# A graph network in five rounds: more source buffers, a quotient in PSUM, and a new order of work

## The diff under test

- Dense steps: round 2 gets 97 of them instead of 86, and round 3 the 11 fewer. In round 0 their parts are called in another order.
- Round 1: the quotient's intermediates are in a PSUM pair of banks (UP) and no longer in SBUF; ScalarE squares one row at a time and sums it with `accum_out`, where VectorE had a reduction; the factor `dinv` is folded into the root's argument; relu, exponential and the product with them are made one chunk ahead; ScalarE writes the rows out after the squares.
- Round 3: HOP3 has three buffers, ScalarE scales the own rows one chunk ahead, the dense steps stand at other places of the loops, and the second operand's load is issued earlier on the queue.
- Round 4: the sources have eight buffers (V4: the four of before and four halves of the dense buffers DX), so the scatter of a chunk comes seven chunks behind its gather and not three; M4 lies in two dense buffers DY. GpSimd gathers the seam's sums after the scatter of chunk 21, with three scatters of chunks left.
- DSQ has three buffers, and the variance of the last, short dense block is computed four steps later.

```diff
     table, at = {}, 0
-    plan = [(0, [1] * (NCH - 1) + [0], 5), (1, [0] * NCH, 6), (2, spread(86, NCH - 2) + [0, 0], 6)]
+    plan = [(0, [1] * (NCH - 1) + [0], 5), (1, [0] * NCH, 6), (2, spread(97, NCH - 2) + [0, 0], 6)]
     left = TICKS - at_most(plan) - 6
...
         DY = [sb(f"DY{k}", [P, DC, D]) for k in range(3)]
-        DSQ = [sb(f"DSQ{k}", [P, G, D]) for k in range(2)]
+
+        V4 = V + [t[:, k:k + C, :] for t in DX for k in (0, C)]
+        DSQ = [sb(f"DSQ{k}", [P, G, D]) for k in range(3)]
         DXT = [sb(f"DXT{k}", [D + 1, DC * P]) for k in range(2)]
...
 
-        space = sb("space", [P, 11072])
+        space = sb("space", [P, 10520])
         place = [0]
...
         MM = [carve(C, D) for k in range(2)]
-        LZ, GZ, U2, U3, SQ1 = (carve(C, D) for _ in range(5))
+        LZ, GZ, SQ1 = (carve(C, D) for _ in range(3))
 
         MO = [carve(C, D, again=k == 0) for k in range(2)]
-        HOP, HOP3 = ([carve(C, D) for k in range(2)] for _ in range(2))
+        HOP, HOP3 = [carve(C, D) for k in range(2)], [carve(C, D) for k in range(3)]
         SQ3 = carve(C, D)
...
         XB = [carve(C, D) for k in range(2)]
-        M4 = [carve(C, W4) for k in range(2)]
+        M4 = [t[:, :, :].rearrange("p t d -> p (t d)")[:, 0:C * W4].rearrange("p (t d) -> p t d", d=W4) for t in DY[0:2]]
         XA = [carve(C, D) for k in range(2)]
...
 
-        bank = [ctx.enter_context(nc.psum_tensor(f"bank{i}", [P, 512], F32)) for i in range(8)]
+        bank = [ctx.enter_context(nc.psum_tensor(f"bank{i}", [P, 512], F32)) for i in range(6)]
+        pair = ctx.enter_context(nc.psum_tensor("pair", [P, 1024], F32))
+        bank += [pair[:, 0:512], pair[:, 512:1024]]
+
+        UP = pair[:, 0:C * D].rearrange("p (t d) -> p t d", d=D)
         psT = [bank[0], bank[1]]
...
 
-        gv = Ring(sems("gv", 4), {r: real for r in ROUNDS})
+        gv = Ring(sems("gv", 4), {r: real for r in ROUNDS[:4]})
+        g4 = Ring(sems("g4", len(V4)), {4: real})
         gx = Ring(sems("gx", 4), {0: wide_of})
...
                 for n in range(NCH + lag):
+                    if r == 3:
+                        load_second(n + 3)
                     store_sums(r, n)
...
                         load_own(r, n - lag + 4)
-                        if r == 3:
-                            load_second(n - lag + 3)
                     for i in TICK[r, n] if has(n) else ():
...
                         after(pool, run, r, n - 4)
-                    if r == 4 and has(n - 4):
-                        pool.wait_ge(turned, turns.no[4, n - 4, "v", len(groups(real(n - 4))) - 1] + 1)
-                    gather(V[gv.slot(r, n)], row_i, first_col(r, n), real(n), table[r], gv, r, n)
-                    if r == 4 and n == 3:
-                        for k in range(3):
-                            pool.wait_ge(d_stored[k], 16 * len(range(k, ND, 3)))
-                    if r == 4 and has(n - 3):
-                        scatter(n - 3)
-                if r == 4:
-                    scatter(LAST - 2)
-                ends(r)
-            scatter(LAST - 1)
-            scatter(LAST)
+                    if r < 4:
+                        gather(V[gv.slot(r, n)], row_i, first_col(r, n), real(n), table[r], gv, r, n)
+                        continue
+                    ahead = len(V4)
+                    if n == 4:
+                        pool.wait_ge(d_turned, UNITS)
+                        pool.wait_ge(d_arg, ND)
+                    if has(n - ahead):
+                        pool.wait_ge(turned, turns.no[4, n - ahead, "v", len(groups(real(n - ahead))) - 1] + 1)
+                    gather(V4[g4.slot(4, n)], row_i, first_col(4, n), real(n), table[4], g4, 4, n)
+                    if n == ahead - 1:
+                        dense_stored(pool)
+                    if has(n - ahead + 1):
+                        scatter(n - ahead + 1)
+                if r < 4:
+                    ends(r)
+            for n in range(LAST - len(V4) + 2, LAST - 2):
+                scatter(n)
+            ends(4)
+            for n in range(LAST - 2, NCH):
+                scatter(n)
 
...
                     landed(act, ring, r, n - 4)
-                    lo, by = (2 * C if r == 0 else 0), (row_s.by if r == 1 else row_s.root)
+                    lo, by = (2 * C if r == 0 else 0), row_s.root
                     for j in range(wide_of(n)):
...
                         if r in (1, 3):
-                            row = psX[b][j // G][:, j % G * D:(j % G + 1) * D] if r == 1 else HOP3[b][:, j, :]
+                            row = psX[b][j // G][:, j % G * D:(j % G + 1) * D] if r == 1 else HOP3[n % 3][:, j, :]
                             last = act.activation(to, row, ACT.Copy, scale=scale)
...
                     dense_roots(i)
+                for i in second:
+                    dense_stds(i)
+                for i in ticks:
                     dense_scaled(i)
...
 
-            for n in range(NCH + 2):
-                b = n % 2
-                if has(n):
+            def exponents(n):
+                if has(n):
+                    b = n % 2
                     landed(act, gv, 1, n)
...
                     me.send(act.activation(MS[b][:, 0:real(n), D:2 * D], MM[b][:, 0:real(n), :], ACT.Exp), ex, 1, n)
-                if has(n - 1):
-                    evacuate(1, n - 1, "am", wide_of(n - 1))
-                normalise(1, n - 2)
-                if has(n - 1):
-                    for h, at, m in groups(wide_of(n - 1)):
-                        after(act, z_made, 1, n - 1, h)
-                        last = act.activation(SQ1[:, at:at + m, :], by_rows(psX[1 - b][h], m), ACT.Square)
-                    me.send(last, squared, 1, n - 1)
+
+            exponents(0)
+            for n in range(NCH + 2):
+                b, p = n % 2, n - 1
+                if has(p):
+                    evacuate(1, p, "am", wide_of(p))
+                exponents(n + 1)
                 if has(n):
...
                     after(act, run, 1, n)
-                    after(act, am, 1, n - 1)
+                    after(act, am, 1, p)
                     me.mark(act.activation(LZ[:, 0:w, :], AG[1][b][:, 0:w, D:2 * D], ACT.Ln))
...
                     me.send(act.activation(GZ[:, 0:w, :], LZ[:, 0:w, :], ACT.Exp, scale=-1.0), z_guess, 1, n)
-                row_root(1, n - 1)
+                if has(p):
+                    after(act, arg, 1, p - 1)
+                    for h, at, m in groups(wide_of(p)):
+                        after(act, z_made, 1, p, h)
+                        for k in range(m):
+                            last = act.activation(SQ1[:, at + k, :], psX[1 - b][h][:, k * D:(k + 1) * D], ACT.Square,
+                                                  scale=float(D) ** -0.5, accum_out=row_s.t[:, 5, at + k:at + k + 1])
+                    me.send(last, squared, 1, p)
+                normalise(1, n - 2)
+                row_root(1, p)
             for i in TICK[1, "end"]:
...
                     me.send(last, scaled, 3, n)
+
+            own_first(0)
+            for n in range(NCH + 2):
+                ticks = list(TICK[3, n]) if has(n) else []
                 normalise(3, n - 2)
...
                     after(act, arg, 3, n - 2)
-                    me.send(act.activation(SQ3[:, 0:w, :], HOP3[1 - n % 2][:, 0:w, :], ACT.Square), squared, 3, n - 1)
+                    me.send(act.activation(SQ3[:, 0:w, :], HOP3[(n - 1) % 3][:, 0:w, :], ACT.Square), squared, 3, n - 1)
+                own_first(n + 1)
+                dense(ticks[:1])
                 row_root(3, n - 1)
-                dense(TICK[3, n] if has(n) else ())
+                dense(ticks[1:])
             dense(TICK[3, "end"])
...
                     after(act, score, 4, n)
+                    if n == 0:
+                        dense_stored(act)
                     after(act, run, 4, n - 2)
...
                 then(dve.tensor_reduce(row_s.t[:, 5, 0:w], values[:, 0:w, :], AX, ALU.add))
-                if eps is None:
-                    me.send(dve.tensor_scalar(row_s.arg[:, 0:w], row_s.t[:, 5, 0:w], 1.0 / D, EPS, ALU.mult, ALU.add), arg, r, n)
-                else:
-                    me.send(dve.scalar_tensor_tensor(out=row_s.arg[:, 0:w], in0=row_s.t[:, 5, 0:w], scalar=1.0 / D,
-                                                     in1=eps, op0=ALU.mult, op1=ALU.add), arg, r, n)
+                me.send(dve.scalar_tensor_tensor(out=row_s.arg[:, 0:w], in0=row_s.t[:, 5, 0:w], scalar=1.0 / D,
+                                                 in1=eps, op0=ALU.mult, op1=ALU.add), arg, r, n)
 
...
 
-            for n in range(NCH + 1):
-                b = n % 2
-                if has(n):
-                    m, w, at = real(n), wide_of(n), first_col(1, n)
+            def weighted(n):
+                if has(n):
+                    b, m = n % 2, real(n)
                     after(dve, ex, 1, n)
...
```

(107 more changed lines are left out.)

## The program it belongs to

```python
x = _layernorm(x + _L0_gnn_ref(x, edge_index, L0_gnn_W, L0_gnn_b))   # mean over a node's edges of x[src] @ W + b
x = _layernorm(x + _L1_gnn_ref(x, src, dst, L1_gnn_W, L1_gnn_b))
x = _layernorm(x + _L2_gnn_ref(x, edge_index))                        # two hops
x = _layernorm(x + _L3_gnn_ref(x, edge_index, edge_attr_96, ...))
...
def _L1_gnn_ref(feat, src, dst, W, b):
    m = jax.nn.relu(feat[src]) + EPS
    logits = BETA * m
    seg_max = jax.ops.segment_max(logits, dst, num_segments=N)
    ex = jnp.exp(logits - seg_max[dst])
    denom = jax.ops.segment_sum(ex, dst, num_segments=N)
    a = ex / denom[dst]
    msg = jax.ops.segment_sum(a * m, dst, num_segments=N)
    return (feat + msg) @ W + b
...
def _L2_gnn_ref(x, edge_index):
    # norm = 1 / sqrt(deg[src] * deg[dst]), with loops
    def hop(h):
        return jax.ops.segment_sum(norm[:, None] * h[src], dst, num_segments=N)
    h = x
    for _ in range(K_HOPS):
        h = hop(h)
    return h
...
def _L3_gnn_ref(...):
    score = K_h[src] * Q_h[dst] / sqrt(12) * E
    score = jnp.exp(jnp.clip(score.sum(-1, keepdims=True), -5.0, 5.0))
    wV = jax.ops.segment_sum(V_h[src] * score, dst, num_segments=N)
    Z = jax.ops.segment_sum(score, dst, num_segments=N)
    return wV / (Z + 1e-06)
```

## Baseline

| | us |
|---|---|
| median of three runs | 2086.46 (2081.09 to 2092.59) |
| the profiled execution | 2091.19 |
| its span | 2089.4 |

### Profiler output for the unedited kernel

How to read it: one execution, slowest core, us unless ns; L and a number is a source line. 1 busy time by engine, 2 the same in 40 slices (tenths; PEclk the granted TensorE clock), 3 DMA queues, 4 the chain that set the end, 5 groups by cost and what they waited for, 6 DMA issues and landing times.

```text
span 2089.4 us, 27429 instructions
## 1 busy us (share of the span) xinstructions
PE 1222.2 (58%) x6275; PEld 1078.0 (52%) x6275; DVE 1559.8 (75%) x5391; ACT 1384.7 (66%) x4089; POOL 1418.2 (68%) x1391
## 2 busy tenths in 40 slices
PE   2445545454476676777776656666228665656562
PEld 2434545444354554667676645555127654545552
DVE  6878778777588888688887678888627867677674
ACT  1677887877666666578888688888725554545552
POOL 6777777776377777277774676665052777777776
PEclk9877777777555555566756555555566677777776
DMA  3556656564545545388877566665432323323221
GB/s 113 163 188 202 207 168 220 164 219 139 189 140 175 164 161 175 125 266 288 293 256 274 181 234 242 232 236 207 161 99 79 101 91 96 101 86 101 83 64 35
DMA packets 129307, 351.10 MB, mean 168 GB/s; under 512 B 32344, under 2 KB 36279, under 8 KB 129146
## 3 DMA queue, kind: packets, MB, share of 16 engines
q1 hardware_dynamic: 84970, 283.30, 37.8%
q0 software_dynamic: 44176, 66.06, 13.2%
HBM read 167.79 MB, written 182.91 MB: 168 GB/s over the span
## 4 chain that ended last, share of the span: by engine, by line
POOL 35%; ACT 17%; DVE 15%; issue 15%; PE 11%; DMA 6%; SPq 1%; DVEq 0%; POOLq 0%; ACTq 0%
POOL V L629 20%; POOL out_dram L664 10%; POOL XD L629 5%; DVE AG L1422 3%; PE bank L775 3%; PE bank L730 3%; ACT OT L1006 2%; PE bank L723 2%; ACT DY L979 2%; ACT space L1040 2%; ACT space L1132 2%; DVE din_st L1367 2%; DMA XD<-table 2%; ACT DXT L940 1%; ACT OT L1008 1%
## 5 line engine op out<-in xcount | busy, mean ns | idle before, releaser
L629 POOL DMA_INDIRECT V<-table,row_i x784 | 816.8, 1042 | 335.5 <-issue 251.4
L775 PE MATMUL bank<-w1x,DXT 97*128 97x96 f32 x1564 | 330.1, 383 | 160.2 <-ACT DSQ L953 113.0
L775 PEld LDWEIGHTS bank<-w1x,DXT 97*128 97x128 f32 x1564 | 313.0, 296 | 180.1 <-issue 146.6
L723 PE MATMUL bank<-ident,V 128*98 128x128 f32 (+1 forms) x392 | 92.3, 413 | 361.5 <-ACT plain_guess L1023 188.5
L922 ACT ACTIVATE XT<-bank 96x512 f32<-96x512 f32 (+1 forms) x246 | 143.6, 591 | 218.0 <-PE bank L723 217.0
L664 POOL DMA_INDIRECT out_dram<-OT,out_i x197 | 208.9, 1060 | 101.0 <-issue 59.4
L723 PEld LDWEIGHTS bank<-ident,V 128*98 128x98 f32 (+1 forms) x392 | 70.0, 193 | 375.5 <-ACT plain_guess L1023 196.4
L629 POOL DMA_INDIRECT V<-in_x,src_i x196 | 192.6, 983 | 64.8 <-issue 59.1
L629 POOL DMA_INDIRECT XD<-in_x,xd_i x197 | 192.5, 977 | 60.0 <-issue 59.7
L745 PE MATMUL bank<-ident,DX 128*96 128x128 f32 x782 | 189.4, 391 | 0.0
L1422 DVE SCALAR_TENSOR_TENSOR AG<-AG,keep_fwd,space 128x96 f32<-128x96 f32 (+1 forms) x392 | 144.9, 370 | 14.9
(11 more groups left out here) (243 smaller groups left out, 3218.7 us busy)
## 6 DMA issues: line engine op xcount, KB each, us to landing
DX<-in_x SPq DMA_DIRECT2D x39, 960.0 KB, 6.8
out_dram<-DY SPq DMA_DIRECT2D x39, 960.0 KB, 5.5
table<-space SPq DMA_DIRECT2D x96, 384.0 KB, 2.7
table<-OT SPq DMA_DIRECT2D x96, 384.0 KB, 4.5
XD<-table SPq DMA_DIRECT2D x96, 384.0 KB
sums<-AG SPq DMA_DIRECT2D x72, 384.0 KB
sums<-AG SPq DMA_DIRECT2D x24, 768.0 KB
V<-table,row_i POOLq DMA_INDIRECT x784
```

Source lines behind the costliest of these rows:

```text
L629: pool.indirect_dma_start(out=to[:, j, :], out_offset=None, in_=of, in_offset=bass.IndirectOffsetOnAxis(ap=indices[:, at + j:at + j + 1], ...
L723: last = pe.transpose(psT[k % 2][0:rows, j * P:(j + 1) * P], of[:, at + j, :], ident[:, :])
L775: last = pe.matmul(y_bank(k)[:, j * D:(j + 1) * D], DXT[d % 2][:, c * P:(c + 1) * P], w1x[0:D + 1, :], start=True, stop=True)
```

## On the chip

Change in run time: -2.7%.

The kernel after takes 2031.76 us in the median (2027.96 to 2032.2), the one before 2087.3; the ratio is 0.9731 (95% interval 0.9701 to 0.9761). It is 55.5 us faster. The forecast was 99 us, 1988 us with a range of 1955 to 2030, so the direction is right and the size is not.

A forecast was written before the change was run, and what follows sets the result against it. It took GpSimd's issue to bound rounds 0 and 4, VectorE round 1, and VectorE with waits on ScalarE rounds 2 and 3; -38 - 25 - 36 = -99 us, so about 1988 us, range 1955 to 2030.

The forecast's parts named there:

- Round 4, forecast -38: Round 4: eight source buffers let GpSimd issue 32 x 1.25 us = 40 us of gathers in its 40.3 us idle; -38 us.
- Round 1, forecast -25: Round 1: chunks fall from 11.83 to 10.8 us as VectorE loses work; about 1.0 x 24.5 = -25 us.
- a 0.953 us reduction and a 0.62 us wait: Round 1, per chunk: VectorE loses the 0.953 us reduction, and its 0.62 us wait for exponentials hides behind the quotient.
- its busy time stayed under the period: Round 1: ScalarE gets eight small squares for two large ones and stays under the chunk period.
- eight gathers at 1.17 + 0.30 us: Round 1: beyond 10.8 us a chunk, GpSimd's eight gathers leave little more unless they get faster too.
- Rounds 2 and 3, forecast -36: Rounds 2 and 3: 11 dense steps move from round 3 to round 2; +8 and -44, together -36 us.
- The term for round 2: Round 2: 17 us more VectorE work fills a round where VectorE was busy 224 of 260 us; +8 us.
- Round 3 was forecast at -44: Round 3: less 17 us of dense steps and some 25 to 30 us of waits; -44 us.
- the 25 to 30 forecast for waits: Round 3: waits removed, part of them VectorE's wait for ScalarE to free a row buffer; 25 to 30 us.

## Afterwards

### Why the prediction was wrong in size

The kernel went from 2087.3 to 2031.8 us, 55.5 faster; 99 had been forecast (2086.5 to 1988).

**Main cause of the measured gain.** Two parts of the change carry it. The four extra source buffers in round 4 give GpSimd gathers to issue while the first chunk is computed: with them taken out alone the kernel took 2062.1 us, 30 us more, and GpSimd idled 35.57 us before its first scatter. The new order of round 3 (three HOP3 buffers, own rows scaled a chunk ahead, dense steps between the sum and the root) removes waits between ScalarE and VectorE: with it undone alone the kernel took 2058.7 us, 27 us more, and ScalarE's 33.5 us of waits for the root's argument were back. Added up, the two are 57 us, as much as the whole 55.5; the rest of the change, round 1 above all, comes out near zero.

**Round 4, forecast -38, measured -35: right.** The step was that GpSimd issues sixteen instructions per chunk without a pause except for 40.3 us ahead of the first scatter, and that four chunks of gathers, 32 x 1.25 us, fill it. The first scatter now starts 0.30 us behind the last of these gathers, 83 us into the round where it had been 81. New waits of 5.4 and 4.1 us near the end, for the last rows and for the store of sums ahead of the seam's gather, gave a little back.

**Round 1, forecast -25, measured +7: the step that failed.** The prediction took VectorE's work off its chunk time (a 0.953 us reduction and a 0.62 us wait), and passed ScalarE because its busy time stayed under the period. It did not ask in which order ScalarE does that work and who waits for what stands last in it. Eight squares with eight accumulator reads take 1.94 us, and they were put ahead of the writing of the finished rows. TensorE may not overwrite the bank of those rows until they are written: its seed matmuls waited 109.7 us for them in 240 us, and its transposes stand behind the seeds. So the chunks went round a loop over ScalarE and TensorE, and 24 of them took 286.4 us where they had taken 286.9. With the rows written ahead of the squares, and nothing else moved, they took 260.3, round 1 took 299.5 us and not 329.3, and the kernel 2004.1. Of the 44 us between forecast and result, the order is 28.

The order also cost 3.6 us behind the round's last quotient (17.4 us, and 13.8 with the rows first). Another 4 us ahead of the first quotient are there in both: ScalarE now makes the second chunk's exponentials first and waits 6.3 us for its gathers.

```profile
569.07 0.84 ACT L1112 ACTIVATE space<-V 128x768 f32<-128x768 f32 x1 [6.27 <-DMA V<-table,row_i]
```

**VectorE was not the limit of round 1 before, either.** Two things of nearly the same length held the old chunk of 11.83 us. One was GpSimd: eight gathers at 1.168 + 0.305 us are 11.8 us, without a pause. The other was a loop over VectorE's quotient, TensorE's transposes and matmuls, and ScalarE's squares, logarithm and reciprocal. With the quotient in PSUM alone in the old kernel, a gather fell from 1.168 to 1.010 us, and the kernel took 2088.8 us (ratio 1.0006), for the loop stayed, at 11.84 us. The reduction that the forecast took off VectorE is in neither of the two. The new order puts ScalarE's squares behind logarithm and reciprocal, so that these no longer wait for TensorE's matmuls of the chunk before; no run tried that part alone.

**What limits round 1 once the order is mended.** The forecast said that eight gathers at 1.17 + 0.30 us leave little more than 10.8 us a chunk unless they get faster. In fact 8 x 1.47 is 11.8 us, all of the old chunk time, so that 10.8 needed faster gathers already, and I did not see it. They did get faster, and that is what PSUM is for here. In the kernel with the order mended, putting the quotient back in SBUF raised the gathers from 1.03 to 1.11 us, round 1 from 299.5 to 310.7 and the kernel from 2004.1 to 2018.2 us, because now GpSimd sets the chunk. The same edit is worth nothing, or 11 us of a round and 14 of the kernel, by what else holds the chunk. So round 1 with the order mended, 22.5 us shorter than before, is near the forecast 25 partly by luck: half of it comes from shorter gathers, which the forecast did not count.

The Trainium skill says in "SBUF — State Buffer", section "Who interferes with whom", that a VectorE instruction with two SBUF inputs contends with a GpSimd instruction that reads SBUF. The traces agree: with the order mended and the quotient in SBUF, gathers that started during such an operation took 1.56 and 1.68 us, and in the changed kernel those that started during one with an operand in PSUM took 0.94. The same section of the Trainium skill tells of a probe in which `tensor_tensor` did not stall a DMA, and infers as the reason that descriptor generation needs the write interface, which `tensor_tensor` does not take. Here the gathers, which read their indices from SBUF, were held by `tensor_tensor`, so the measurement differs.

**Rounds 2 and 3, forecast -36, measured -29.5.** The term for round 2 was mis-sized: +8 was forecast, +26.6 came. It let most of eleven steps of 1.5 us go into 36 us in which VectorE was free, and gave no working for the 8. They did not go there: VectorE idled 49 us of the round before and 56 after, and ScalarE 53 and 57. With 86 steps put back, round 2 fell by 27.3 us and round 3 rose by 21.8 (2.5 and 2.0 us a step, where a step keeps ScalarE busy for 2.0 to 2.1) and the kernel took 2033.2 us: moving the steps is worth nothing. Round 3 was forecast at -44 and came at -56.1. Its eleven steps gave about 22 us and not 17, and the order 23, near the 25 to 30 forecast for waits. The other 11 us are in neither of these two runs. For rounds 2 and 3 together that is 23.5 us from the order, 5.5 lost by moving the steps, and 11.5 that no run separates.

**Left open.** These 11 us of round 3 can be an effect of both edits together or of the smaller ones (a third DSQ buffer among them); that was not tried. Nor was it tried what makes the idle time of round 2; the DMA engines, busy 0.78 of that round before and 0.76 after, were not ruled out. In round 1 the mean granted clock of TensorE rose from 0.58 to 0.71 of full speed (600 to 840 us), and its busy time fell from 164 to 128 us at nearly the same number of matmuls. That shortens TensorE's part of the loop, and no run isolates it.

### What to carry to other kernels

When work moves to an engine with time to spare, write down the order of that engine's loop and ask what now stands behind the new work and who waits for it: 1.94 us of squares ahead of the row writes cost 30 us, on an engine that was 67% busy. An engine that is seldom idle is not yet the limit: follow one chunk's chain through all engines, back to the same operation of the chunk before. Idle time in a stage is not room for more steps unless something shows that they can go there; round 2, with VectorE 83% busy, grew by 2.5 us for each step of 1.8 us. Before counting on a gain, multiply out the next limit (8 x 1.47 us = 11.8 us) and compare it with the period that you forecast.

### What the runs showed of the hardware

GpSimd's gathers were not of one length, and the traces of round 1 give a rule for it. GpSimd and VectorE in the old kernel, in order of time:

```profile
606.61 1.25 POOL L629 DMA_INDIRECT V<-table,row_i  x1 [0.30 <-issue]
608.16 1.68 POOL L629 DMA_INDIRECT V<-table,row_i  x1 [0.30 <-issue]
...
606.08 0.96 DVE L1547 TENSOR_TENSOR space<-AG,space 128x768 f32<-128x768 f32 x1 [0.61 <-ACT space L1103]
...
608.07 0.96 DVE L1550 TENSOR_TENSOR space<-AG,space 128x768 f32<-128x768 f32 x1
```

The two operations ended 0.43 and 0.87 us after the gathers had started, and each gather ended about 0.82 us after that. A gather that started while a VectorE operation with two SBUF inputs was running took as long as the rest of that operation and 0.82 us more, and never less than 0.94. From 600 to 840 us in the old kernel this fits within 0.02 us for 58 of the 59 gathers that started during one of the five 128x768 operations of this kind; the last started together with the operation and took 0.94. It fits for 41 of the 46 that started during the running sum's shorter operations. An operation that began after the gather had started did not lengthen it, nor did one with an operand in PSUM (36 gathers in the kernel after, all 0.94 to 0.95 us) or the reduction with its one input (8 gathers, the same).

It also explains why the gathers took 1.11 us with the quotient in SBUF in the mended kernel and 1.17 in the old one, with much the same four operations. One gather per chunk starts during VectorE's product with the exponentials: 0.62 us before its end in the old kernel and 0.11 us in the mended one, on average (L1536 and L1578). So one gather of eight is 0.45 us longer or 0.02, which is 0.05 us in the mean.

With two intermediates in PSUM the mean fell from 1.168 to 1.010 us in the old kernel, and VectorE's operations took the same time: 0.96 to 0.97 us on the PSUM operands against 0.96 us in SBUF.

```profile
L1600 DVE SCALAR_TENSOR_TENSOR pair<-pair,space 128x768 f32<-128x768 f32 x20 | 19.3, 966 | 0.7
```

This is one of VectorE's three groups of the kernel after that write the pair, 600 to 840 us (busy, mean ns, idle before); the others took 967 and 962 ns. A square with an accumulator on ScalarE shows as two entries, the activation (261 ns) and a read of the accumulator (222 ns), which overlap: sixteen of them took 1.94 us, 0.24 us a row.
